# A two-layer graph network: a drain of TensorE's queue at the end of each step of the edge stage, and registers loaded one part earlier

### What is the reference?

```python
e = edge_emb[edge_type]
x_src, x_dst = node_embeddings[src], node_embeddings[dst]
messages = (x_src + e) @ msg_W + msg_b
att_in = concatenate([x_src, x_dst, e, task_rep], axis=-1)
edge_delta = tanh(gelu(att_in @ att_W1 + att_b1) @ att_W2 + att_b2)
edge_weight = 1.0 + edge_scale * edge_delta
messages = (messages * (1.0 + 0.5 * tanh(msg_gamma)) + msg_beta) * edge_weight
agg = segment_sum(messages, dst)
deg = segment_sum(edge_weight[:, 0], dst)
```

### What was edited?

TensorE's step loads the window registers of the next group behind its own projections, ahead of the pair product and the sums, instead of at the start of the next step.

```diff
             @block.tensor
             def _(eng):
+                ahead = {0: windows(eng, 0)}
+
                 def step(g, r, n):
                     if has(g):
-                        w = windows(eng, g)
+                        w = ahead.pop(g)
                         wait(eng, gelu_ready, (g - 1) * 2)
                         if pair_of(g - 1) is not None:
                             eng.wait_ge(u_out, pair_of(g - 1) + 1)
@@
                                 ins.then_inc(z_ready, 2)
                             elif k % 2 == 1:
                                 ins.then_inc(z_ready, 1)
+                    if has(g + 1):
+                        ahead[g + 1] = windows(eng, g + 1)
                     p = pair_of(g)
                     if p is not None:
                         eng.wait_ge(gelu_ready, g * 2)
@@
                             wait(eng, summed, (g - 3) * SG + k + 1)
                             eng.matmul(bank(4 + k)[0:WIN, 0:AW], place[q % 3][:, k * WIN:(k + 1) * WIN],
                                        gath3(q)[:, k, D:SW], start=True, stop=True).then_inc(sums_ready, 1)
+                    if has(g - 2) or pair_of(g) is not None:
+                        eng.drain()
                 over_groups(step, RING, 2)
```

### Where does the old version spend its time?

How to read it: one execution, slowest core, us unless ns; L and a number is a source line. 1 busy time by engine, 2 the same in 40 slices (tenths; PEclk the granted TensorE clock), 3 DMA queues, 4 the chain that set the end, 5 groups by cost and what they waited for, 6 DMA issues and landing times. The chain is left out here.

```text
span 1634.5 us, 18507 instructions
## 1 busy us (share of the span) xinstructions
PE 970.9 (59%) x4908; PEld 726.1 (44%) x4908; DVE 891.2 (55%) x2651; ACT 602.2 (37%) x1472; POOL 969.0 (59%) x913
## 2 busy tenths in 40 slices
PE   5311231241303420579856988888888888988874
PEld 4311121031203410457634666666666666765443
DVE  5446374174726464235414666666676666666356
ACT  5333322143231243124313454454554444455122
POOL 3576767657666665623535776677676776664023
PEclk9755555555555555779977999999999999999787
DMA  5657555555655465232345666666666666666302
GB/s 142 124 177 244 174 170 169 168 177 187 222 202 192 162 240 184 79 71 68 101 125 150 197 192 199 183 188 197 195 189 196 195 194 193 195 193 128 79 12 67
DMA packets 113267, 266.57 MB, mean 163 GB/s; under 512 B 26715, under 2 KB 60896, under 8 KB 107024
## 3 DMA queue, kind: packets, MB, share of 16 engines
q0 software_dynamic: 54560, 166.61, 35.3%
q1 hardware_dynamic: 56816, 97.03, 18.7%
q10 hardware_dynamic: 1792, 1.75, 0.4%
HBM read 195.82 MB, written 68.81 MB: 162 GB/s over the span
## 5 line engine op out<-in xcount | busy, mean ns | idle before, releaser
L684 POOL DMA_INDIRECT gath<-hp_d,chain_src x391 | 386.2, 988 | 192.0 <-issue 125.8
L1520 POOL DMA_INDIRECT gath<-pm_d,srcs x353 | 377.0, 1068 | 159.5 <-issue 92.5
L969 DVE SCALAR_TENSOR_TENSOR hist<-hist,smask,gath 128x256 f32<-128x256 f32 x390 | 189.0, 485 | 182.9 <-issue 59.5
L727 ACT ACTIVATE gath<-gath,chain_w 128x256 f32<-128x256 f32 x391 | 165.3, 497 | 311.8 <-DMA gath<-hp_d,chain_src 246.0
L1570 PE MATMUL ps<-qw,halves 128*128 x1275 | 217.1, 278 | 57.1 <-issue 35.6
L1611 DVE TENSOR_TENSOR acc<-ps,acc 112x272 f32 x425 | 187.1, 440 | 73.3 <-DVE acc L1611 30.8
L1572 PE MATMUL ps<-gath,ident 128*128 128x256 f32 x706 | 215.3, 386 | 5.6 <-issue 5.5
L1591 PE MATMUL ps<-gath,place 128*112 128x272 f32 x706 | 184.4, 404 | 31.9 <-ACT place L1553 29.3
L1624 DVE CUSTOM_DVE_ANT_0 gath<-gath,w2b 128x256 f32<-128x256 f32 x353 | 131.7, 422 | 129.9 <-issue 72.3
L1532 ACT ACTIVATE gath<-ps 128x512 f32<-128x512 f32 x178 | 100.6, 589 | 273.5 <-PE ps L1572 161.7
L861 PE MATMUL ps<-win_hot,node_hot 128*112 128x28 bf16 x391 | 46.9, 237 | 256.1 <-issue 196.8
(11 more groups left out here) (277 smaller groups left out, 1446.5 us busy)
## 6 DMA issues: line engine op xcount, KB each, us to landing
hist_d<-hist SPq DMA_DIRECT2D x48, 1024.0 KB
key<-node_row_d SPq DMA_DIRECT2D x107, 112.0 KB
pm_d<-pm_b SPq DMA_DIRECT2D x7, 896.0 KB, 5.1
gath<-hp_d,chain_src POOLq DMA_INDIRECT x391
gath<-pm_d,srcs POOLq DMA_INDIRECT x353
hp_d<-hpo SPq DMA_DIRECT2D x7, 448.0 KB, 3.2
hb_d<-hb_b SPq DMA_DIRECT2D x7, 448.0 KB, 5.2
qw<-hb_d SPq DMA_DIRECT2D x7, 448.0 KB, 7.5
```

What stands on the lines that cost most here:

```text
L684: eng.indirect_dma_start(row_at(j), None, hp_d[:, :], bass.IndirectOffsetOnAxis(ap=chain_src[:, j:j + 1], axis=0)).then_inc(got[q % RINGG] ...
L727: eng.activation(row_at(j), row_at(j), ACT.Copy, scale=chain_w[:, j:j + 1]).then_inc(gw_ready, 1)
L969: eng.scalar_tensor_tensor(out=state_at(j), in0=state_at(j - 1) if j else first_state[:, :], scalar=smask[:, j:j + 1], in1=row_at(j), op0= ...
L1520: eng.indirect_dma_start(gath3(g % RING)[:, k, 0:2 * D], None, pm_d[:, :], bass.IndirectOffsetOnAxis(ap=srcs[:, g * SG + k:g * SG + k + 1] ...
```

### How long did it take before?

| what | before |
|---|---|
| time, median of 3 runs | 1639.54 us (1638.98 to 1650.77) |
| time of the profiled execution | 1636.61 us |
| its span in the profile | 1634.5 us |
| TensorE busy over the span | 970.9 us (59%) |
| TensorE weight loads (beside the matmuls) | 726.1 us (44%) |
| VectorE, ScalarE, GpSimd busy | 891.2, 602.2, 969.0 us |
| gathers of the edge stage (L1520, all but the first ring buffer's) | 353, 1068 ns each |
| sums in the edge stage (L1591), records | 706, 404 ns each |
| first and last f32 product of the projections (L1572) | 899.7 and 1499.6 us |

### Faster or slower?

The kernel needs nearly the same time, 0.43% more.

| what | before | with the change |
|---|---|---|
| time, median of 42 runs each | 1646.18 us (1630.29 to 1658.84) | 1651.40 us (1643.18 to 1660.46) |
| ratio | | 1.0043, 95% interval 1.0028 to 1.0058 |
| span of the profiled execution | 1634.5 us | 1651.6 us |
| ahead of the edge stage's first projection | 847.9 us | 854.8 us |
| edge stage, first projection to last sum | 669.6 us | 679.0 us |

The kernel is slower by 0.43%, a small difference, but the whole interval of the ratio lies above 1. Of the 17.1 us between the two profiled spans only the 9.4 us of the edge stage are the change's; the 6.9 us ahead of it lie in work that the change doesn't touch, and the execution profiled before was one of the quicker ones (1636.61 us beside a median of 1646.18).

A forecast was written before the change was run, and what follows sets the result against it. TensorE was taken to bound the edge stage. Of its 60 to 70 us of idle time, 30 to 60 us of drain price, partly absorbed, left some 20 to 25: 1639.5 - 22 = about 1617 us, range 1580 to 1668.

The forecast's parts named there:

- the chances: For the whole kernel: faster by over 1% 0.46, within 1% 0.27, slower by over 1% 0.27.
- TensorE sets the pace: Edge stage: TensorE busy 87 us of each 100, against 72 for GpSimd and 67 for VectorE.
- no more than that can be won: Edge stage: TensorE's idle 0.5 to 0.7 us a group, 60 to 70 us in all, caps the gain.
- The late Gelus push back the scaled matrices: Ahead of the sums: Gelus started by late projection signals delay the scaled matrices, a wait of 37.6 us that goes.
- The price is 30 to 60 us for 107 drains: At each step's end: an emptied queue shows gaps of 0.25 to 0.3 us, the last sum's signal 0.6 us.
- the step's signals are out about then: At each drain: nothing new enters the queue until the step has ended, so its signals come at worst at its end.
- a single 0.6 us at its upper end: Behind the last sum: its signal came 0.6 us late, counted in the 30 to 60 us for 107 drains.
- The drain brings the late signals out at the step's end: At each step's end: Gelus and scaling (1.08 + 0.7 + 1.2 us) then just fit under the next 3.05 us of projections.
- The registers are loaded earlier, and partly absorb the price: In front of the projections: 33.4 us of issue waits partly absorbed by the earlier register load.
- The rival: TensorE's matmuls run behind their records and it is full already; each drain adds a bare 0.3 us, about 1672 us.

### Why was the prediction wrong?

The forecast was 1617 us, faster by 22; the time is 1651.4 us, slower by 0.43% than before. It lies inside the stated range, and in the middle band of the chances (within 1%), but on the other side of before. So the direction was wrong.

The main cause: a drain costs more than the stalls that it ends. Each of the 107 drains empties TensorE's queue at a bare price of 0.52 us. With the gathers left out, so that no signal was late, the edge stage took 563.7 us without drains and 619.4 us with them, 55.7 us more. With the gathers in place the same drains lengthened the stage by only 9.4 us (669.6 to 679.0), so some 46 us were earned back, and not enough, because each drain also had to sit out signals that were still late.

- "TensorE sets the pace; the stage takes 600 us, 5.6 us a group; it idles 0.5 to 0.7 us a group, 60 to 70 us." The stage was taken too short: it is 669.6 us, 6.26 us a group. The idle time was nearly right all the same: beyond one wait of 12.5 us near its start the gaps were 77 us in the stage, 0.72 us a group. That "no more than that can be won" doesn't hold: with the gathers left out the stage was 105.9 us shorter (563.7 us), since matmuls at the lower clock and lost overlap are no gaps.
- "The late Gelus push back the scaled matrices that the sums wait for, and the drain ends that." Right. Gaps ahead of the sums fell from 40.4 to 1.8 us. With them went five short dips of the granted clock to 0.50, most of which followed such stalls (behind one of 2.60 us four sums took 3.23 us instead of 2.00): 8.6 us that the prediction hadn't counted. Loading the registers earlier without a drain kept stalls and dips and took 1641.57 us beside 1640.62, so this was the drain's doing.
- "The price is 30 to 60 us for 107 drains, set against 60 to 70 us of idle time that goes." This is the step that failed. The price counted the restart of an emptied queue and put the wait for the late signals at each drain at next to nothing ("the step's signals are out about then"). The gaps behind the drains were 98.7 us: 37.0 us from a drain's end to the next matmul, 0.27 us at the median, which the estimate had about right, and 61.7 us from the last record's end to the drain's end, for which the estimate had nothing more than a single 0.6 us at its upper end. Without gathers these 61.7 us are 5.1. The bare price of 55.7 us would by itself have fitted into the 30 to 60; with the signals to sit out, the old idle time came back behind the drains. The gaps ahead of the projections rose by 69.0 us. The sum that should have been made is 69.0 ahead of the projections - 38.6 ahead of the sums - 10.3 in other gaps - 10.6 in shorter matmul records = +9.5 us.
- "The drain brings the late signals out at the step's end." Half right. A drain brings them nearer to the end of the work: over the Gelus that found ScalarE idle, the median time behind the projection's modelled end was 1.90 us before, 0.33 us with the change and 0.04 us with a second drain right behind the projections. But it doesn't bring them out at once. That second drain still ended 0.58 us on average behind the last record (leaving out the first one, at the stage's start, 14.3 us), and the kernel took 1702.86 us. The signals are late because of the gathers: without gathers each drain ended 0.05 us behind the last record; with half the bytes per gather still 0.55 us. A drain thus sits out in the open what a full queue had partly hidden.
- "The registers are loaded earlier, and partly absorb the price." Right, but only together with the drain. With the load behind the drain the restart grew to 0.66 us at the median and the kernel took 1661.84 us, ratio 1.0111 to before; of 39.0 us of longer restarts 27.6 came back, since the drains ended closer behind the last record.
- The rival, "the late signals are the true ends of matmuls that run behind their records, TensorE is full, each drain adds 0.3 us, 1672 us", had the side right and the reason wrong. TensorE wasn't full: without gathers the same matmuls ran in a stage 105.9 us shorter, with 1.0 us of gaps behind one wait of 17.3 us near its start. And one step of the changed kernel raised the last signals of four sums within 0.13 us, by the semaphores' updates in the trace, where such sums take 1.83 us to run: held signals, not late matmuls.

What stays open is what in a gather holds TensorE's signals, its issuing by GpSimd or its rows and landing signals, and why an emptied queue shortens the hold. It decides how the time could be won, not why the drain lost.

### What carries over to other kernels?

A drain on an engine that is nearly full has a price even when nothing is late: here 0.52 us, of which the trace shows only 0.32 us as a gap, because the overlap of back-to-back matmuls goes too. Measure that price where nothing can be earned back, and set it against the stalls one by one, before putting a drain in a loop of 100 steps. If signals come late, first find out whose work makes them late (leave that work out and look). Emptying the queue brought them closer behind the work here, but each drain had to wait out what was left of the lateness, and that ate the gain. And where a drain stays, let register loads come before it.

### What did the runs show of the hardware?

- TensorE's completion signals were late by the gathers of GpSimd. In the kernel before, Gelus that found ScalarE idle began 1.90 us (median over 123) behind the modelled end of their projection; with gathers left out, 0.04 us (median over 212), with and without drains. ScalarE's own signals were not late: from its tanh to its scaling of the same logits, which waits for the tanh's signal, the kernel before shows 0.032 to 0.034 us in all 97 pairs of records from 895 to 1490 us. The lateness didn't depend on bytes (0.58 us mean tail with 512 floats a row, 0.55 us with 256). In the changed kernel itself the last gather's issue ended at 1511.5 us, and the six drains of the stage after it all had tails of 0.05 us; the three before had 0.07, 1.55 and 0.80 us.
- A stall of 2.60 us in the midst of a busy stretch was followed by 3.4 us at the granted clock of 0.50; one of 2.55 us, up to 1207.9 us, was not. The drains' gaps, about 0.9 us in every step, didn't lower it: it was 1.00 in all six stretches of 100 us from 900 to 1500 us.
- The changed kernel's times scatter less: 17 us between the lowest and the highest of 42 runs, against 29 us before.
